# Cross-attention steps: the row maxima are turned by a product whose stationary tile has 100 columns, 96 of them zero, in place of 4

## What was changed

In the cross steps `mneg` gets 96 columns more, ahead of the four maxima, which are set to zero once at the start. The product that turns the maxima has all 100 columns as its stationary tile and writes partitions 0 to 99 of `psS` in place of 96 to 99. The rows that VectorE reads afterwards are the same. The self steps already have such a product, of 66 columns.

```diff
-        mneg = sb("mneg", [P, 2 * NT])
+        mneg = sb("mneg", [P, CT + 2 * NT])
...
                 else:
-                    mm(psS[MR, 0:P], mneg[:, :], ident[:, :], start=True, stop=True).then_inc(f.m_ps, 1)
+                    mm(psS[0:MR.stop, 0:P], mneg[:, :], ident[:, :], start=True, stop=True).then_inc(f.m_ps, 1)
...
-                nc.vector.tensor_reduce(mneg[:, :], mx[:, :, :], AX.X, ALU.max, negate=True).then_inc(f.mx_rdy, 1)
+                nc.vector.tensor_reduce(mneg[:, MR], mx[:, :, :], AX.X, ALU.max, negate=True).then_inc(f.mx_rdy, 1)
...
             ms(mneg1[:, :], 0.0)
+            ms(mneg[:, :], 0.0)
```

## The program it belongs to

```python
def _attn(x, ctx, Wq, Wk, Wv, Wo, bo):
    q = (x @ Wq).reshape(b, n, HEADS, DHEAD)
    k = (ctx @ Wk).reshape(b, m, HEADS, DHEAD)
    v = (ctx @ Wv).reshape(b, m, HEADS, DHEAD)
    sim = jnp.einsum('bihd,bjhd->bhij', q, k) * DHEAD ** (-0.5)
    attn = jax.nn.softmax(sim, axis=-1)
    out = jnp.einsum('bhij,bjhd->bihd', attn, v).reshape(b, n, INNER)
    return out @ Wo + bo

h = _ln(x, g1, be1)
x = _attn(h, h, Wq1, Wk1, Wv1, Wo1, bo1) + x
h = _ln(x, g2, be2)
x = _attn(h, context, Wq2, Wk2, Wv2, Wo2, bo2) + x
h = _ln(x, g3, be3)
y = h @ Wp + bp
a, gate = (y[..., :FF_HID], y[..., FF_HID:])
x = a * jax.nn.gelu(gate, approximate=False) @ W2 + b2 + x
```

## Baseline

| | before |
|---|---|
| time, median of 3 | 529.04 us (528.97 to 530.84) |
| profiled execution, slowest of 8 cores (core 4) | 528.8 us span |
| spans of the 8 cores | 519.9 to 528.8 us |
| mean granted TensorE clock of the 8 cores | 0.974 to 0.997 |
| PE busy | 507.3 us (96%) |
| VectorE (DVE) busy | 390.1 us (74%) |
| ScalarE (ACT) busy | 316.3 us (60%) |
| GpSimd (POOL) busy | 157.0 us (30%) |
| TensorE's share of the chain that ended last | 89% |

### Profiler output for the unedited kernel

The page is one execution under the profiler, slowest core; times in us unless marked ns, Lnnn a source line. Parts: engine busy times, 40 slices in busy tenths (PEclk is TensorE's granted clock), DMA queues, the critical chain, the costliest instruction groups (busy, mean ns, idle before and its releaser), DMA issues.

```text
span 528.8 us, 7804 instructions; the slowest of 8 cores (519.9 to 528.8 us)
## 1 busy us (share of the span) xinstructions
PE 507.3 (96%) x2722; PEld 402.8 (76%) x2722; DVE 390.1 (74%) x696; ACT 316.3 (60%) x461; POOL 157.0 (30%) x236
## 2 busy tenths in 40 slices
PE   5689999999999999999999999999999999999987
PEld 5478888877777877877787787878778787877766
DVE  4356788888897878768787877879887687878353
ACT  2055566666467566656656665665766566566662
POOL 4354676884380032230302204112011101001010
PEclk8679999999999999999999999999999999999998
DMA  7970000401000000000000000000000000000000
GB/s 173 147 113 1 2 0 1 96 1 61 0 2 1 0 1 0 2 1 1 0 1 0 2 0 2 0 1 0 2 0 1 0 2 0 1 1 1 0 1 20
DMA packets 9714, 8.46 MB, mean 16 GB/s; under 512 B 5772, under 2 KB 8844, under 8 KB 9548
## 3 DMA queue, kind: packets, MB, share of 16 engines
q1 hardware_dynamic: 9244, 7.70, 8.1%
q10 hardware_dynamic: 432, 0.27, 0.3%
HBM read 7.71 MB, written 0.26 MB: 15 GB/s over the span
## 4 chain that ended last, share of the span: by engine, by line
PE 89%; DMA 4%; issue 3%; DVE 2%; SPq 1%; ACT 1%; POOL 0%; POOLq 0%; DVEq 0%; ACTq 0%
PE psO L482 9%; PE psS L384 9%; PE psO L489 9%; PE psO L484 9%; PE psB L449 5%; PE psB L447 5%; PE psB L446 5%; PE psA L449 5%; PE psA L446 4%; PE psA L447 4%; DMA raw_b<-in_wkT 4%; PE psA L406 4%; PE psB L512 3%; PE psM L512 2%; PE psO L464 2%
## 5 line engine op out<-in xcount | busy, mean ns | idle before, releaser
L935 DVE TENSOR_REDUCE mx<-psS 128x1 f32<-128x402 f32 x256 | 137.8, 570 | 45.9 <-PE psS L384 45.6
L975 DVE TENSOR_TENSOR PL<-Pf,PH 128x1024 fp32r<-128x1024 f32 (+1 forms) x124 | 149.9, 1209 | 19.9 <-ACT PH L797 18.4
L1369 POOL TENSOR_TENSOR xacc<-osum,xacc 128x256 f32<-128x256 f32 x30 | 29.8, 994 | 282.0 <-ACT osum L783 161.4
L795 ACT ACTIVATE Pf<-psB 128x1024 f32<-128x1024 f32 (+1 forms) x56 | 54.0, 964 | 54.9 <-PE psB L449 54.6
L482 PE MATMUL psO<-PH,cvH 128*97 128x512 f32 (+1 forms) x208 | 85.8, 412 | 0.5 <-ACT osb L804 0.5
L795 ACT ACTIVATE Pf<-psA 128x1024 f32<-128x1024 f32 (+1 forms) x56 | 54.0, 965 | 51.8 <-PE psA L449 51.6
L484 PE MATMUL psO<-PH,cvL 128*96 128x512 f32 (+1 forms) x208 | 81.7, 393 | 0.0
L384 PE MATMUL psS<-cTH,qH 96*128 96x402 f32 x256 | 74.8, 351 | 0.7 <-issue 0.6
L489 PE MATMUL psO<-PL,cvH 128*97 128x512 f32 (+1 forms) x208 | 66.5, 395 | 0.0
L384 PEld LDWEIGHTS psS<-cTH,qH 96*128 96x128 f32 x256 | 48.0, 189 | 15.9 <-DVE mx L935 1.9
L797 ACT ACTIVATE PH<-psA 128x1024 fp32r<-128x1024 f32 (+1 forms) x56 | 53.6, 957 | 0.0
(11 more groups left out here) (170 smaller groups left out, 900.9 us busy)
## 6 DMA issues: line engine op xcount, KB each, us to landing
cT_in<-in_ctxT SPq DMA_DIRECT2D x2, 600.4 KB
c_in<-in_ctxN SPq DMA_DIRECT2D x2, 576.0 KB
wv_sb<-in_wv SPq DMA_DIRECT2D x1, 512.0 KB, 10.7
wvo<-in_wo SPq DMA_DIRECT2D x1, 512.0 KB, 15.5
raw_b<-in_wqT SPq DMA_DIRECT2D x1, 512.0 KB, 14.0
raw_a<-in_wo SPq DMA_DIRECT2D x1, 512.0 KB, 11.9
wqk<-in_wp SPq DMA_DIRECT2D x1, 512.0 KB, 3.7
wqk<-in_wq SPq DMA_DIRECT2D x1, 384.0 KB, 6.9
```

What stands on the lines that cost most here:

```text
L795: nc.scalar.activation(Pf[b][0:rows, 0:w], src, ACT.Exp).then_inc(f.exp_done, 1)
L935: nc.vector.tensor_reduce(mx[:, f.chunks[c][0], i:i + 1], psS[:, c % 2 * BANK:c % 2 * BANK + SW], AX.X, ALU.max).then_inc(f.s_used, 1)
L975: nc.vector.tensor_tensor(PL[b][0:rows, 0:w], Pf[b][0:rows, 0:w], f32(PH[b][0:rows, 0:w]), ALU.subtract).then_inc(f.pl_rdy, 1)
L1369: nc.gpsimd.tensor_tensor(xacc[par][:, :, :], osum[hh][:, :, :], xacc[par][:, :, :], ALU.add).then_inc(f.add_done, 1)
```

## Expected

The prediction took TensorE to bound the cross steps. Saving 0.10 + 0.13 = 0.23 us at each of 15 turning products gave 3.4 us, so 529.0 - 3.4 = 525.6 us, with a range of 524.4 to 527.4 us.

## Measured

Run time went down by 0.66%.

The kernel after takes 525.88 us (median of 6 runs, 523.62 to 527.04); the kernel before, run beside it on the same chip, takes 529.41 us (median of 6). The ratio is 0.9934, 95% interval 0.9910 to 0.9958: 3.5 us less, with 2.2 to 4.8 us inside the interval.

The account below looks back on a forecast made before the run.

Parts of the forecast that it names:

- the array emptying between whole-width products and the narrow one: At the turning product in cross steps: switching to the narrow product and back costs 0.10 + 0.13 = 0.23 us.
- The wider loads: Stationary loads of the turning product grow from 84 ns towards 190 ns, but run beside matmuls at the 0.09 us pace.
- strongest way to a slower kernel: Gap belongs to any lone float32 pair, both wider loads exposed: 3.2 us added, 532.2 us; slower by over 0.5%: 0.04.
- TensorE bounds the cross steps: TensorE is busy 96% of the span, 89% of the last-ending chain; changes at the turning product should reach the end.
- The pair of instructions of the wide product: At the turning product: a wide pair needs 0.18 us where the narrow one takes 0.31.
- The sum: Over the cross steps: 15 x 0.23 = 3.4 us saved; the first turning may add a little.

## Looking back

### Why the prediction was right

**The product was dear for being narrow, and widening it gave back about what was forecast.** The product that turns the row maxima had a stationary tile of 4 columns; with 100 columns, 96 of them zero, it costs less. The forecast took 0.23 us a turning, 0.10 us on the way in and 0.13 us on the way out, for the array emptying between whole-width products and the narrow one. The distance from the first to the last of 16 turnings went from 345.0 to 341.3 us (341.4 on other cores), 0.24 us each. In the last of them the way in became 0.09 us shorter (0.33 to 0.24) and the way to the second product behind 0.17 us (0.62 to 0.45). The forecast was 525.6 us, the time 525.88 us, inside 524.4 to 527.4 us.

**The main cause is that a float32 product of 64 columns or fewer breaks the stream of weight loads here, and one of 66 or more doesn't.** With the maxima at partition 32 of a stationary tile of 64 columns the distance was 345.8 us and the kernel took 529.26 us beside 528.89 us for the kernel before; with 66 columns, all else equal, 341.5 us and 526.06 us. With 4 or 64 columns the weight loads stop ahead of this product (0.42 us idle) and behind it (0.22 us with 4 columns, 0.17 us with 64); with 66 or 100 they don't. That 4 to 64 columns make a narrower mode of the array and 66 or 100 the whole width is read from these times, as the records don't name a mode.

The Trainium skill, TensorEngine Tiling (Array Packing), section Tiling Modes (Available Configurations, Key Properties), lists modes of 128, 64 and 32 columns and says that "Changing tiling mode (not just tile) drains the TensorE". The step between 64 and 66 columns and the idle loads on both sides of the narrow product agree with that.

The number of columns alone doesn't decide it. In the self steps of the kernel before, value products of float32r data (one instruction each; the view shows the type as f32) have 64 columns and stand between ones of 65. Their loads idle 0.1 us in 64 places, against 6.3 us in 15 for the 4-column product (the line's group of instructions, then a stretch of the timeline):

```profile
L465 PEld LDWEIGHTS psO<-PH,vst 128*64 128x64 f32 x64 | 8.9, 138 | 0.1
...
91.94 0.28 PE L464 MATMUL psO<-PH,vst 128*65 128x256 f32 x1
91.94 0.13 PEld L465 LDWEIGHTS psO<-PH,vst 128*64 128x64 f32 x1
92.05 0.28 PE L465 MATMUL psO<-PH,vst 128*64 128x256 f32 x1
92.06 0.13 PEld L466 LDWEIGHTS psO<-PL,vst 128*65 128x65 f32 x1
92.17 0.28 PE L466 MATMUL psO<-PL,vst 128*65 128x256 f32 x1
```

So the step at 64 columns is shown for the float32 product in two instructions. What spares the float32r ones wasn't tried.

**It is paid once for each visit, not for each instruction.** A second 4-column product right behind the first cost 0.21 us, a second 100-column one 0.20 us; a 4-column product by itself in another place cost 0.50 us. So about 0.3 us of a lone visit are the changes and the lost overlap; the widening saved 0.24 us of it.

**The wider loads were hidden, as forecast.** They went from 84 to 167 ns and started under the matmul ahead. The prediction's strongest way to a slower kernel, 532.2 us, needed the gap to belong to any lone float32 pair and both wider loads to stand exposed. After the change the lone wide pair comes 0.24 us behind the product ahead of it, at the ordinary distance, so the first half of it was false.

**Nearly all of it reached the end, as TensorE bounds the cross steps.** Its busy share stayed 96%, and the eight cores agree within 0.1 us on the distance before and on the one after. The exception is the first cross step. There 0.26 us are gained by the product behind the turning, but the third score product then waits for VectorE to write the turned maxima (its load idles 0.29 us), and by the next product for the maxima 0.09 us of the gain are left.

**Two terms were off, and that the sum fitted so well is in part luck.** The pair of instructions of the wide product was put at 0.18 us, by the pace of four other float32 instructions; alone in the stream, the next product started 0.13 us behind it. The sum took 0.23 us for every turning. The way from one turning to the next became about 0.1 us shorter in the first cross step, 0.14 to 0.26 us in the following eight and 0.30 to 0.36 us in the last six; why it differs stays open. The distance leaves out the way into the first turning (0.09 us shorter) and the way out of the last (0.17 us): 3.6 + 0.09 + 0.17 make 3.9 us. The medians moved by 3.5 us, which their interval (2.2 to 4.8 us) can't tell from that or from the forecast 3.4 us.

### What to carry to other kernels

Where TensorE bounds a stretch, try to pad a small float32 product in a stream of whole-width ones with zero columns until it takes the whole width too (66 were enough here, 64 were not). The sign to look for is a weight load with idle time released by nothing but issue, which starts together with its own matmul; the 64-column float32r products here didn't show it, and had nothing to gain. Padding was free, as the wider load ran under the matmul ahead: 100 columns took no longer than 66. If small products must stay narrow, put them next to each other: the second cost 0.21 us where a lone one cost 0.50 us.

### What the runs showed of the hardware that was not expected

- The first load behind such a change isn't hidden, so its length counts: with 64 columns (134 ns) the distance was 0.8 us longer over 15 turnings than with 4 columns (84 ns), 0.05 us each. At whole width it doesn't count: with 66 columns (138 ns) the distance was 341.5 us on average over the cores, with 100 (167 ns) 341.4 us.
- Of two kinds of products with 64 stationary columns only one broke the stream of loads: the float32 one did (0.42 us idle ahead of it), the float32r ones between 65-column ones did not (0.1 us in 64 places).
- The distance between the first and the last turning repeats to 0.1 us on eight cores (to 0.3 us with 64 columns), while the first cross step starts 7 us apart on cores of one execution (135.1 to 142.4 us). A distance between two marks in the trace resolved 0.05 us a step; medians of the slowest core did not.
- In the self steps score products with 64 rows (the other dimension of the array) stand between ones with 128, and the loads of their line idle 3.2 us in 15 places, released by issue. Whether this is the same cost for rows wasn't tried.
